# One plan read per four tiles, a logistic by Ln and Exp, copies on another engine, and ScalarE tables placed by hand in a four-layer mixture kernel

## The diff under test

The plan becomes two tables: `loads` (expert, home, fresh) and `places` (home, home of three tiles before). TensorE reads `places` for four tiles at once, in layers 0 and 1. SyncE reads `loads` for four tiles at once in layer 1 only, where the weights get eight homes in place of four, and the down weights are loaded with the gate and up weights, under one semaphore. In layer 1 the reciprocal on VectorE is replaced by Ln and Exp(-x) on ScalarE, and the copy of the turned rows goes from ScalarE to VectorE. In all stages the table loads of ScalarE are written by hand; the set used in layer 1's tiles holds both Ln and Exp.

```diff
+EXP, SIGMOID, SILU, LN_EXP = "exp_and_others", "sigmoid_and_others", "silu_and_others", "natural_log_exp_and_others"
...
-EXPERT, HOME, OLD_HOME, FRESH = range(4)
+EXPERT, FRESH, LOAD_HOME = range(3)
+HOME, OLD_HOME = range(2)
...
+    def loads_of(self, eng, n, count):
+        v = self.read(eng, self.loads, n, count)
+        ...
+        return [bounded(k) for k in range(count)]
...
     def homes(self, eng, n):
-        fields = self.read(eng, n)
-        return self.within(fields[HOME], RING - 1), self.within(fields[OLD_HOME], RING - 1)
+        v = self.read(eng, self.places, n, RING)
+        return [(self.within(v[2 * k + HOME], self.count - 1), ...) for k in range(RING)]
...
# chain stage, ScalarE
             def gate(i):
+                act.preload_act_table_set(SILU)
                 for b in range(NB):
...
             def exponents(i):
+                act.preload_act_table_set(EXP)
                 act.wait_ge(route_step, PLACED * i + CHOSEN)
...
             def sigmoid_in(i):
+                act.preload_act_table_set(SIGMOID)
                 act.wait_ge(x_added, i + 1)
...
# tiles stage
+        together, homes = planned is not None and r.homes > RING, r.homes if planned else RING
...
                     if planned:
-                        e, at, fresh = planned.load_of(sp, t.n)
+                        if together and t.j == 0:
+                            loads[:] = planned.loads_of(sp, t.n, RING)
+                        e, at, fresh = loads[t.j] if together else planned.load_of(sp, t.n)
                         after(sp, gu_done, t.n - RING + 1)
                         sp.dma_start(whole(wgu, at), ..., cond=fresh).then_inc(gu_in[t.j], 16)
+                        if together:
+                            sp.dma_start(whole(wd, at), ..., cond=fresh).then_inc(gu_in[t.j], 16)
...
-                if d.exists(n_t):
+                if not together and d.exists(n_t):
...
-                pe.wait_ge(gu_in[t.j], 16 * (t.q + 1))
+                pe.wait_ge(gu_in[t.j], (32 if together else 16) * (t.q + 1))
...
-                at, d_at = planned.homes(pe, t.n) if planned else (t.j, d.j)
+                if planned and t.j == 0:
+                    places[:] = planned.homes(pe, t.n)
+                at, d_at = places[t.j] if planned else (t.j, d.j)
...
+        def keep_x(eng, t):
+            eng.wait_ge(x_turned, t.n + 1)
+            after(eng, gu_done, t.n - RING + 1)
+            if low:
+                eng.tensor_copy(xgT[t.j][:, :, :], ps_x[:, :, :]).then_inc(x_kept, 1)
+            else:
+                eng.activation(xgT[t.j][:, :, :], ps_x[:, :, :], ACT.Copy).then_inc(x_kept, 1)
...
+            def invert(t):
+                act.wait_ge(chain, t.n + 1)
+                act.activation(logs[t.j][:, :], den[t.j][:, :], ACT.Ln).then_inc(inverted, 1)
+                act.wait_ge(inverted, 2 * t.n + 1)
+                act.activation(den[t.j][:, :], logs[t.j][:, :], ACT.Exp, scale=-1.0).then_inc(inverted, 1)
...
# ScalarE's step
-                if ahead.exists(n_t):
-                    keep_x(ahead)
+                if not low and ahead.exists(n_t):
+                    keep_x(act, ahead)
                 if t.exists(n_t):
                     gate(t)
                 if m.exists(n_t):
                     keep_mid(m)
+                if low and t.exists(n_t):
+                    invert(t)
...
# VectorE
                     dve.tensor_scalar(den[t.j][:, :], sil[t.j][:, :], 1.0, None, ALU.add).then_inc(chain, 1)
-                    dve.wait_ge(chain, 2 * t.n + 1)
-                        dve.reciprocal(den[t.j][:, :], den[t.j][:, :]).then_inc(chain, 1)
...
+                ahead = t.back(-1)
+                if low and ahead.exists(n_t):
+                    keep_x(dve, ahead)
                 if t.exists(n_t):
                     middle(t)
...
-    ... Route(64, 64, 8, P, seq_major=True), ...
+    ... Route(64, 64, 8, P, seq_major=True, homes=8), ...
```

More of the change, by code:

```diff
@@ L381, with __init__ @@
 class Route:
-    def __init__(self, routed, total, top, tile, capacity=None, seq_major=False):
+    def __init__(self, routed, total, top, tile, capacity=None, seq_major=False, homes=4):
+        self.homes = homes
         self.routed, self.total, self.top, self.tile, self.capacity, self.seq_major = routed, total, top, tile, capacity, seq_major
@@ L399, with __init__, read @@
 LAG = 3
-EXPERT, HOME, OLD_HOME, FRESH = range(4)
+EXPERT, FRESH, LOAD_HOME = range(3)
+HOME, OLD_HOME = range(2)
 class Planned:
[L406 to L410, removed]
+    def __init__(self, nc, plan, r):
+        self.nc, self.total, self.count = nc, r.total, r.homes
+        self.loads, self.places = plan
+    def read(self, eng, plan, n, count):
+        rows = plan[0:1, bass.ds(n, count), :].rearrange("a n f -> a (n f)")
         return self.nc.values_load_multi_w_load_instructions(
-            row, engines=[eng.engine], min_val=0, max_val=self.total - 1,
+            rows, engines=[eng.engine], min_val=0, max_val=self.total - 1,
             skip_runtime_bounds_check_because="the routing stage writes every field of the row within its bound")[1]
@@ L416, in within @@
         return self.nc.s_assert_within(value, 0, top, skip_runtime_bounds_check_because="the routing stage keeps it within")
+    def loads_of(self, eng, n, count):
+        v = self.read(eng, self.loads, n, count)
+        bounded = lambda k: (self.within(v[3 * k + EXPERT], self.total - 1), self.within(v[3 * k + LOAD_HOME], self.count - 1),
+                             self.within(v[3 * k + FRESH], 1))
+        return [bounded(k) for k in range(count)]
     def load_of(self, eng, n):
-        fields = self.read(eng, n)
-        return self.within(fields[EXPERT], self.total - 1), self.within(fields[HOME], RING - 1), self.within(fields[FRESH], 1)
+        return self.loads_of(eng, n, 1)[0]
     def homes(self, eng, n):
-        fields = self.read(eng, n)
-        return self.within(fields[HOME], RING - 1), self.within(fields[OLD_HOME], RING - 1)
+        v = self.read(eng, self.places, n, RING)
+        return [(self.within(v[2 * k + HOME], self.count - 1), self.within(v[2 * k + OLD_HOME], self.count - 1)) for k in range(RING)]
 STEPS = P // BATCH
@@ L629, in _ @@
             n_t = r.tiles
-            column = lambda c: plan[:, 0:n_t, c]
-            then(dve.memset(plan[:, :, :], 0))
+            loads, places = plan
+            column = lambda c: loads[:, 0:n_t, c]
+            dve.memset(loads[:, :, :], 0)
+            then(dve.memset(places[:, :, :], 0))
             dve.wait_ge(experts_in, 16)
@@ L638, in _ @@
             then(dve.tensor_copy(order_i[:, :], order[:, :]))
-            dve.tensor_scalar(column(HOME), order_i[:, :], RING - 1, None, ALU.bitwise_and)
-            then(dve.tensor_scalar(plan[:, LAG:n_t + LAG, OLD_HOME], order_i[:, :], RING - 1, None, ALU.bitwise_and))
+            dve.tensor_scalar(column(LOAD_HOME), order_i[:, :], r.homes - 1, None, ALU.bitwise_and)
+            dve.tensor_scalar(places[:, 0:n_t, HOME], order_i[:, :], r.homes - 1, None, ALU.bitwise_and)
+            then(dve.tensor_scalar(places[:, LAG:n_t + LAG, OLD_HOME], order_i[:, :], r.homes - 1, None, ALU.bitwise_and))
 def send_turns(eng, tile_work, side, side_turn, turns=None):
@@ L1075, in sigmoid_out @@
             def sigmoid_out(i):
+                if i == TT - 1:
+                    act.preload_act_table_set(SIGMOID)
                 act.wait_ge(y_added, i + 1)
@@ L1312, in tiles_stage @@
         ring = lambda n, shape, d=dtype, count=RING: [s.sb(f"{n}{j}", shape, d) for j in range(count)]
-        wgu, wd = s.sb("wgu", [P, RING, CT, 2 * inner], dtype), s.sb("wd", [IP, RING, IC, DIM], dtype)
+        together, homes = planned is not None and r.homes > RING, r.homes if planned else RING
+        wgu, wd = s.sb("wgu", [P, homes, CT, 2 * inner], dtype), s.sb("wd", [IP, homes, IC, DIM], dtype)
         xg, xgT = ring("xg", [T, r.row]), ring("xgT", [P, CT, T])
@@ L1319, in tiles_stage @@
         if low:
-            gu, den = ring("gu", [T, 2 * inner]), ring("den", [T, inner])
+            gu, den, logs = ring("gu", [T, 2 * inner]), ring("den", [T, inner]), ring("logs", [T, inner], FP32)
         ps_x = s.ps("ps_x", [P, CT, T], dtype)
@@ L1326, in tiles_stage @@
         gu_in, down_in, xg_in, y_out = ([s.sem(f"{n}{j}") for j in range(RING)] for n in ("gu_in", "down_in", "xg_in", "y_out"))
-        names = ("x_turned", "x_kept", "gu_done", "gu_kept", "act_done", "mid_done", "m_turned", "m_kept", "y_done", "y_kept", "chain", "gated")
-        x_turned, x_kept, gu_done, gu_kept, act_done, mid_done, m_turned, m_kept, y_done, y_kept, chain, gated = (s.sem(n) for n in names)
+        names = ("x_turned", "x_kept", "gu_done", "gu_kept", "act_done", "mid_done", "m_turned", "m_kept", "y_done", "y_kept", "chain", "gated", "inverted")
+        x_turned, x_kept, gu_done, gu_kept, act_done, mid_done, m_turned, m_kept, y_done, y_kept, chain, gated, inverted = (s.sem(n) for n in names)
```

(29 more changed lines are left out.)

## The computation

```python
top 8 of 64 experts per token, weights renormalized
sorted_inputs = take(x2d, token_idx).astype(bfloat16)
layer_w0 = ragged_dot(sorted_inputs, gate_k, group_sizes, bfloat16)     # [16384, 192]
layer_w1 = ragged_dot(sorted_inputs, up_k, group_sizes, bfloat16)
intermediate = silu(layer_w0) * layer_w1
expert_out = ragged_dot(intermediate, down_k, group_sizes, bfloat16)    # [16384, 512]
out = einsum("tke,tk->te", unsorted, routing_weights)
```

## The kernel as it stood

| | |
|---|---|
| median of 3 runs | 3673.23 us (3668.06 to 3680.43) |
| profiled execution | 3665.83 us, span 3664.3 us, mean granted TensorE clock 0.836 |
| TensorE matmul / weight load busy | 1972.2 us (54%) / 1059.3 us (29%) |
| VectorE / ScalarE / GpSimd busy | 2367.4 us (65%) / 1063.4 us (29%) / 1797.4 us (49%) |
| reciprocal of layer 1's logistic (L1544) | 192 times, 1353 ns each, from 2114.1 to 2636.3 us |

### Profiler output for the unedited kernel

How to read it: one execution, slowest core, us unless ns; L and a number is a source line. 1 busy time by engine, 2 the same in 40 slices (tenths; PEclk the granted TensorE clock), 3 DMA queues, 4 the chain that set the end, 5 groups by cost and what they waited for, 6 DMA issues and landing times. The chain is left out here.

```text
span 3664.3 us, 45318 instructions
## 1 busy us (share of the span) xinstructions
PE 1972.2 (54%) x8343; PEld 1059.3 (29%) x8360; DVE 2367.4 (65%) x3312; ACT 1063.4 (29%) x1935; POOL 1797.4 (49%) x1938
## 2 busy tenths in 40 slices
PE   0000004159999999951411077777635444439997
PEld 0000002135555555531201033333313222323332
DVE  5686885138888888856575367777767777731211
ACT  0001000024444444410111056666524443421111
POOL 0003551555555555547057356555567777532332
PEclk9999998579999999985655589999956666669998
DMA  8976778444344343226723265455273222119996
GB/s 212 201 173 127 149 149 300 179 169 145 120 151 137 135 157 115 81 93 177 322 101 116 80 192 175 162 159 183 93 193 99 80 56 57 29 46 259 278 263 182
DMA packets 229974, 558.53 MB, mean 152 GB/s; under 512 B 75261, under 2 KB 100478, under 8 KB 222596
## 3 DMA queue, kind: packets, MB, share of 16 engines
q1 hardware_dynamic: 144868, 317.70, 27.4%
q0 software_dynamic: 60976, 187.20, 17.6%
q10 hardware_dynamic: 24048, 52.70, 6.0%
HBM read 636.95 MB, written 289.52 MB: 253 GB/s over the span
## 5 line engine op out<-in xcount | busy, mean ns | idle before, releaser
L1452 PE MATMUL tiles_ps_g<-tiles_wgu,tiles_xgT 128*128 (+1 forms) x2056 | 621.6, 440 | 47.5 <-issue 22.3
L1470 PE MATMUL tiles_ps_y<-tiles_wd,tiles_midT 128*128 (+2 forms) x1222 | 512.4, 536 | 5.8
L1835 POOL TENSOR_TENSOR all_hT<-all_hT 128x512 f32<-128x512 f32 x192 | 327.8, 1717 | 77.9 <-DVE all_hT L1774 70.4
L1452 PEld LDWEIGHTS tiles_ps_g<-tiles_wgu,tiles_xgT 128*128 128x128 f32 (+2 forms) x2056 | 284.0, 145 | 250.0 <-issue 138.8
L1494 ACT ACTIVATE tiles_xgT<-tiles_ps_x 128x512 bf16<-128x512 bf16 (+2 forms) x353 | 196.9, 558 | 428.1 <-PE tiles_ps_x L1440 427.7
L1420 POOL DMA_DIRECT2D l_y_rows<-tiles_y x289 | 164.3, 568 | 315.0 <-DVE tiles_y L1558 295.4
L732 POOL DMA_INDIRECT l_x_rows<-send_rows,send_picked x208 | 213.0, 1024 | 139.4 <-DVE send_picked L700 76.3
L1452 PE MATMUL tiles_ps_u<-tiles_wgu,tiles_xgT 128*128 x776 | 266.1, 486 | 0.0
L1544 DVE RECIPROCAL tiles_den<-tiles_den 128x192 bf16<-128x192 bf16 x192 | 259.8, 1353 | 6.6
L1470 PEld LDWEIGHTS tiles_ps_y<-tiles_wd,tiles_midT 128*128 128x128 f32 (+2 forms) x1222 | 170.6, 151 | 169.8 <-issue 148.7
L1506 ACT ACTIVATE tiles_sil<-tiles_ps_g 128x384 f32<-128x384 f32 (+1 forms) x161 | 68.2, 424 | 509.4 <-PE tiles_ps_u L1452 341.3
(11 more groups left out here) (302 smaller groups left out, 4617.4 us busy)
## 6 DMA issues: line engine op xcount, KB each, us to landing
tiles_wgu<-l_gate_up SPq DMA_DIRECT2D x97, 1536.0 KB
tiles_wd<-l_down SPq DMA_DIRECT2D x97, 768.0 KB
tiles_wgu<-l_gate_up_bf SPq DMA_DIRECT2D x192, 384.0 KB
l_x_rows<-route_zeros SPq DMA_DIRECT2D x24, 2048.0 KB, 29.7
tiles_wgu<-in_l_gate_up SPq DMA_DIRECT2D x64, 768.0 KB
tiles_wd<-l_down_bf SPq DMA_DIRECT2D x192, 192.0 KB
l_gate_up<-unpack_gate_up_out ACTq DMA_DIRECT2D x68, 384.0 KB
tiles_xg<-l_x_rows SPq DMA_DIRECT2D x97, 256.0 KB, 2.7
```

Source lines behind the costliest of these rows:

```text
L1452: last = pe.matmul(ps[b][:, 0:hi - lo], xgT[t.j][:, kt, :], home(wgu, at, kt)[:, lo:hi], start=kt == 0, stop=kt == CT - 1)
L1470: last = pe.matmul(ps_y[t.j % 2][:, :], midT[t.j][:, c, :], home(wd, at, c), start=c == 0, stop=c == IC - 1)
L1835: add = lambda a, b: pool.tensor_tensor(a, a, b, ALU.add).then_inc(self.sums, 1)
```

## Measured

New time over old: 0.9849, so faster.

The changed kernel takes 3617.47 us (median of 4 runs, 3613.95 to 3623.47) against 3671.19 us before in the same measurement: ratio 0.9849, 95% interval 0.9834 to 0.9864. Its profiled execution has a span of 3621.9 us. I measure a stage of tiles from the first turning of rows on TensorE to the last, and the chain stage from its first quantized tile on VectorE to its last.

What follows compares the result with a forecast made beforehand. No engine was full in layer 1's tiles; after the change TensorE and ScalarE would both allow about 2.4 us a tile. 192 x (2.78 - 2.42) = 69 us less, plus 0 to 5 us in the chain stage: 3605 us, range 3565 to 3650.

Steps and rivals of the forecast that it cites:

- TensorE's 0.52 us of idle time a tile, ahead of turning the rows: Layer 1's tiles: laid to TensorE's plan read and SyncE's late rows; reading once per four tiles removes about 0.4 us a tile.
- VectorE to fall to about 1.4 us a tile: Layer 1's tiles: VectorE loses the 1353 ns reciprocal and gains the 597 ns copy, from 2.17 us a tile.
- ScalarE to rise to 1.84: Layer 1's tiles: from 1.71 us, copy out, two 363 ns passes in; period 2.2 to 2.4 us with VectorE's round trip.
- The rival, ScalarE pacing at 2.9 us: Layer 1's tiles: ScalarE's trip through VectorE's addition sets the pace, kernel slower at about 3695 us; chance of slower 0.06.
- Layer 0's tiles were to gain nothing: Layer 0's tiles: fewer reads gain nothing, TensorE being busy in all 780 us; ScalarE has room for extra table loads.
- The chain stage was given 0 to 5 us of gain: Chain stage: 1.28 us table loads keep their number and come at most a little earlier; 0 to 5 us.
- The down weights, asked for earlier: Layer 1's weight loads: the first product waits for half as much again, but several tiles ahead; no size given.
- The sum: Whole kernel: layer 1's 192 tiles going from 2.78 to 2.42 us give 69 us less; forecast 3605 us.

## Afterwards

### Why the prediction was right, and where it was not

**The main cause.** The gain is made in layer 1's tiles, 522.5 to 460.3 us, and it hangs on the plan being read once for four tiles. Before the change SyncE set the pace: it read the plan twice a tile and waited 0.4 us in 300. With SyncE back on two reads a tile (and on four homes and the later load of the down weights that go with them) the stage took 524.6 us and the kernel 3690.8 us; with only TensorE back on one read a tile, 507.6 and 3665.0 us; with the whole old plan, but the new logistic and copy, 524.3 and 3683.9 us. With the grouped reads, but the old reciprocal and copy, the stage took 486.4 us: 36.1 of the 62.2 us come with the reads alone, and the other 26.1 us only when the reciprocal and the copy change as well.

**The prediction laid TensorE's 0.52 us of idle time a tile, ahead of turning the rows, to the two readers and expected 0.4 us of it back, 69 us in all.** The readers were the right place to look, and the total came near: 522.5/191 = 2.74 us a tile before and 460.3/191 = 2.41 after, 0.33 us a tile. But the step did not go as it was told, and that the total is near is in part luck. The idle time ahead of turning the rows fell by 0.12 us a tile only, from 0.52 to 0.40, because one read of eight integers still stops TensorE for 1.43 us once in four tiles. TensorE's idle time before the gate and up products went as well, 18.2 us in 300 before and none after, 0.17 us a tile. And the grouped reads alone were worth 36.1/191 = 0.19 us a tile, half of what they were given; the other 0.14 us came with the exchange between the engines, which the prediction had not counted as a gain. It also did not see that the two readers are limits in parallel, not terms that add: SyncE's is 2.75 us a tile (524.6/191), TensorE's 2.66 us (507.6/191). The latter was measured with rows of two integers, whose stops of 0.76 us are longer than the 0.58 us of the kernel before, so with the old rows it may be lower. With the new logistic and copy in place, grouping TensorE's reads alone gained nothing (524.6 against 524.3 us). And the prediction left SyncE's waits unread, which would have told which one came first.

**It expected VectorE to fall to about 1.4 us a tile, and ScalarE to rise to 1.84.** VectorE has 274.91/192 = 1.43, ScalarE 341.19/192 = 1.78; Ln and Exp took 363 ns each. On VectorE two misses cancel: the copy took 415 ns where the sum had ScalarE's 597, and the addition of 1 went from 282 to 455 ns on average between 2200 and 2500 us. But the prediction did not say what this exchange is worth alone, and it depends on the reads: beside the old plan nothing (524.3 against 522.5 us), beside the grouped reads 26 us (486.4 against 460.3 us). With the reciprocal kept, TensorE waited 22.9 us in 300 for the gated middle; without, 2.4. An engine with slack of its own was still part of a chain of dependent steps that was long enough to be waited for. The reciprocal and the copy were put back together, so how the 26 us divide between them is open.

**The rival, ScalarE pacing at 2.9 us because it waits for VectorE's addition between its exponentials,** did not come. That wait is 30.5 us over 124 tiles, 0.25 us a tile; in ScalarE's order the copy of the turned middle stands in between, which leaves the addition time to finish.

**Layer 0's tiles were to gain nothing.** Right: TensorE is busy 828.24 us in the stretch from 777 to 1635 us before and 829.50 after, and layer 1's rows start to turn at 2109.2 and 2111.7 us. ScalarE makes 162 table loads there where it made 125, 47 us more work in 858, and had the room for it, as forecast.

**The chain stage was given 0 to 5 us of gain from hand-placed tables. This step failed:** it lost 10.6 us, 533.1 to 543.7. The prediction looked at the number of loads and took an earlier place to be harmless. The Silu load was moved from behind the first scaled copy of u to ahead of it; ScalarE gets there with that copy's input ready, so the load delays whoever waits for the copy: over the stage GpSimd's waits for it grew from 51.5 to 76.0 us, and TensorE, which ahead of its next products had waited 9.7 us for VectorE, now waits 15.2 us for this copy. Of the 1.28 us of each load about 0.7 came through (10.6 us over 15 pieces). With this one load put back behind the copy GpSimd's waits were 53.0 us and TensorE's 9.7 us again, and the stage took 532.9 us and the kernel 3604.1 us. The Trainium skill, ScalarE: Activation LUTs, section "What ACT_TABLE_LOAD costs", gives about 1283 ns for the load, which the trace shows (1.28), and a drain of about 1380 ns on top, which it does not: before the change the load starts 0.02 us after the copy's end, and the Silu 0.01 us after the load's end.

**The down weights, asked for earlier and under one semaphore,** cost nothing: before, TensorE waited 3.1 us in 300 for gate and up weights, and after no such wait is listed.

**The sum.** 3671.2 - 62.2 + 10.6 = 3619.6 us, and 3617.5 was measured. That these meet so closely is in part chance: in the two profiled executions the part behind the chain stage differs by another 7.0 us (422.7 and 429.7), and their spans by 42.4 us. The forecast of 3605 was 12 us too low: the table load cost 10.6 us where 0 to 5 us of gain were given, and the tiles gave 62 us and not 69. The 154 us that another variant lost (single reads of rows of three and two integers, 3837.4 us against 3683.9 for rows of four) are not in the forecast, as the change never reads that way in layer 1; why short rows read more slowly stays open.

### What to carry to other kernels

Look at the waits of every sequencer, the one that only issues transfers too: an instruction stream that has next to no waits (0.4 us in 300 here) is the first suspect for the pace, whatever the busy shares of the engines say, and putting its work back alone tests it. Read values for several turns of a loop at once on every engine that reads them, as one engine left with single reads was enough here to hold the pace; a grouped read is not free either (1.43 us for eight integers on TensorE). Judge a change on a compute engine only after that is done: the same exchange was worth nothing beside single reads and 26 us beside grouped ones. A table load placed by hand belongs where its engine is idle; where the engine arrives late, put it behind the last result that others wait for.

### What was not expected of the hardware

- From SyncE's issue of the gate and up weights to that of the down weights it was 1.32 us with a single read of a row of three integers between them, 1.05 us with one of four integers, and 0.57 us without a read. So the first read cost about 0.75 us and the second about 0.5 us, each with the wait instruction that stands beside it. The Trainium skill, DMA: Bandwidth & Descriptors, section "Latency and other measured facts", puts a floor of about 600 ns under such a load; the four-integer read lies below it by these differences, the three-integer read above.
- TensorE's stop for the grouped read of eight integers was 1.43 us on average over 31 stops between 2200 and 2500 us, 1.62 us at most. It is most of the idle time that is left in its order there; no run takes it away.
- VectorE copied 128x512 bf16 from PSUM in 415 ns where ScalarE took 597.
- The addition of 1 on VectorE takes 0.21 us (median of 41) when GpSimd runs no multiply at its start. When it starts while one of GpSimd's multiplies runs, it ends 0.06 to 0.10 us after that multiply, in all 83 such cases between 2200 and 2500 us of the changed kernel, and takes up to 0.60 us. In the changed kernel most start early in a multiply (median 586 ns, before 210). The Trainium skill, SBUF — State Buffer, section "SBUF: two separate sides", says that GpSimd and VectorE, in its modes that use two ports, share a port pair that one instruction holds to its end; the ends of these additions right behind the multiplies agree, and the mode of the addition is not in the trace.

```profile
2304.49 0.54 POOL L1422 TENSOR_TENSOR tiles_mid<-tiles_sil,tiles_gu 128x192 bf16<-128x192 bf16 x1 [0.16 <-POOL tiles_sil L1419]
2304.51 0.59 DVE L1591 TENSOR_SCALAR tiles_den<-tiles_sil 128x192 bf16<-128x192 bf16 x1 [0.66 <-ACT tiles_sil L1544]
```
